# Attention rows gathered by tile into a ring of 80 and read by slot registers, weighed out of place by ScalarE, with residuals streamed

## The edit

The attention layers gather one tile once (782, of which 12 come row by row from SyncE) into a ring of 80 places and three behind it. The step's place in the ring is a number computed at the start of the kernel and loaded into registers by the engine that weighs. The weighed rows go to a tile of their own, `weighed`, of 16 places with fixed addresses, which TensorE reads. The logit columns of tiles are copied into a ring of their own; a window of 16 tiles is turned on TensorE and spread over the steps by a matmul with 0/1 matrices (`twice`) that are read from DRAM for each batch. The residual rows are read block by block from DRAM in place of a tile in SBUF, and written back where a later layer needs them.

```diff
-GRING = GV * UG
+GRING = 5 * UG
+FILL_SEMS = 6
...
+BY_DVE = ()
...
-                gather_rows(pool, rows, W4, table, rows_src, step_done, GRING)
+                for k in range(KG):
+                    for t in range(filled(k - 1), filled(k)):
+                        if t in GAT_OWN_TILES:
+                            continue
+                        if t >= GRING:
+                            pool.wait_ge(step_done, min(t - GRING + NB, LIVE))
+                        nc.gpsimd.indirect_dma_start(
+                            out=rows[:, t % GRING, :], out_offset=None, in_=table,
+                            in_offset=bass.IndirectOffsetOnAxis(ap=index[:, t:t + 1], axis=0),
+                        ).then_inc(slot_full[k % FILL_SEMS], 16)
...
+        def rows_of(eng, regs, steps):
+
+            eng.load(regs, slots[0:1, steps.start:steps.stop])
+            return [rows[:, bass.ds(nc.s_assert_within(eng.snap(r), 0, GRING + GAT_OWN_PLACES - 1,
+                                                       skip_runtime_bounds_check_because=why_slot), 1),
+                         :].rearrange("p o w -> p (o w)") for r in regs]
...
                     for s in range(UG):
-                        if s < live(k) and s not in by_pool(k):
+                        if s % half == 0:
+                            weights_of_half(k, s // half)
+                        if s % 4 == 0:
+                            steps = rows_of(act, regs, range(k * UG + s, k * UG + s + 4))
+                        if s in by_act(k):
+                            if k:
+                                act.wait_ge(step_done, (k - 1) * UG + s + 1)
                             for h in range(H):
-                                a = step_heads(k, s)[:, h, 0:DH]
-                                ins = nc.scalar.mul(a, a, ex[:, k % GV, s, h:h + 1])
+                                ins = nc.scalar.mul(step_heads(weighed[:, s, :])[:, h, 0:DH], step_heads(steps[s % 4])[:, h, 0:DH],
+                                                    ex[:, k % GV, s, h:h + 1])
                             ins.then_inc(scaled, 1)
...
+                def window(k):
+
+                    dve.load(window_reg, windows[0:1, k:k + 1])
+                    at = nc.s_assert_within(dve.snap(window_reg[0]), 0, GRING - 1, skip_runtime_bounds_check_because=why_slot)
+                    view = el_ring[:, bass.ds(at, UG), :].rearrange("p t h -> p (t h)")
+                    dve.lower_ap(view)
+                    return view
+
+                def frame(k, view):
+                    dve.wait_ge(el_filled, k + 1)
+                    if k:
+                        dve.wait_ge(window_done, k)
+                    nc.vector.tensor_copy(el_window[:].rearrange("p t h -> p (t h)"), view).then_inc(el_framed, 1)
+
+                def copy_window(k):
+                    dve.wait_ge(window_done, k + 1)
+                    nc.vector.tensor_copy(el_tiles[:], el_t).then_inc(window_read, 1)
...
                     rescale(k, acc[0])
                     accumulate(k, 0, acc[0])
-                    if n:
-                        within_rows(n)
                     accumulate(k, 1, acc[1])
+                    if n:
+                        at = window(n)
+                        fill(n)
+                        frame(n, at)
+                    accumulate(k, 2, acc[2])
                     if k != KG - 2:
                         one_hots(k, 1)
+                    accumulate(k, 3, acc[3])
+                    if n:
+                        copy_window(n)
+                    acc = accs(k, 1)
+                    accumulate(k, 4, acc[0])
+                    if n:
+                        within_rows(n)
...
                     if n:
                         edge_sums(n)
                         logits(n)
-                    accumulate(k, 10, acc[2])
-                    if n and n + 1 < KG:
-                        logit_parts(n + 1)
                     accumulate(k, 11, acc[3])
...
+                def el_of_edges(k):
+                    pe.wait_ge(flags[k % GV], k // GV * 80 + 80)
+                    pe.wait_ge(window_read, k + 1)
+                    nc.tensor.matmul(el_s, el_tiles[:], twice[:, k % GV, :], start=True, stop=True)
+                    nc.tensor.matmul(el_t, twice[:, k % GV, :], el_tiles[:], start=True, stop=True).then_inc(elt_done, 1)
...
-                        nc.tensor.matmul(ps[j % banks][:, 0:W4], hot[:, j, :], step_rows(k, j),
+                        nc.tensor.matmul(ps[j % banks][:, 0:W4], hot[:, j, :], weighed[:, j, :],
                                          start=True, stop=True).then_inc(step_done, 1)
...
+            def residual_in(self, sp, i):
...
+                of = (x2_dram, h_dram)[n]
+                sp.dma_start(self.res[:, i % RES, :], of[i * P:(i + 1) * P, :]).then_inc(self.res_in[i % RES], 16)
```

More of the change, by code:

```diff
@@ L64 @@
 PLACES = OWN_PLACES + ACT_PLACES
[L65 to L72, removed]
+GAT_OWN_TILE = 62
+GAT_OWN_TILES = tuple(range(GAT_OWN_TILE - 1, T - 1, GAT_OWN_TILE))
+GAT_OWN_PLACES = 3
 LIVE = T + NB - 1
@@ L82, in live, with by_dve, weighed_before, by_act @@
     return min(UG, LIVE - k * UG)
+BY_DVE = ()
 def by_pool(k):
     return tuple(j for j in BY_POOL if k in SHARED and j < live(k))
[L90 to L99, removed]
+def by_dve(k):
+    return tuple(j for j in BY_DVE if k not in SHARED and j < live(k))
+def weighed_before(k, j, engine):
+    whole = sum(len(engine(q)) for q in range(k))
+    return whole + sum(1 for i in engine(k) if i <= j)
+def by_act(k):
+    return tuple(j for j in range(live(k)) if j not in by_pool(k) and j not in by_dve(k))
 def block_at(s):
@@ L473, in _, with own_place @@
                                                        op0=ALU.mult, op1=ALU.add))
-                def own_place(stride, at, places, first):
+                def own_place(slots, stride, at, places, first):
                     quotient(groups_of, tile, stride)
@@ L661, in place_of @@
         return nc.s_assert_within(r, 0, top, skip_runtime_bounds_check_because=why_place)
-    slot_full = [nc.alloc_semaphore(name=f"slot_full{j}") for j in range(max(GRING, TRING))]
+    slot_full = [nc.alloc_semaphore(name=f"slot_full{j}") for j in range(TRING)]
     used = [0] * len(slot_full)
[L666 to L678, removed]
     U8 = 8
@@ L684, in build @@
     why_row = "row numbers are made from src and etype as the gathers' are"
-    why_slot = "slots are numbers modulo TRING, or one of the places behind the ring"
+    why_slot = "slots are numbers modulo the ring, or one of the places behind it"
     def ask_rows(eng, of, numbers, lo, hi, load, flat, size, last, place, full):
@@ L733, in _ @@
                         continue
-                    if fetch and t == TRING // 2:
+                    if fetch and not kept and t == TRING // 2:
                         pool.wait_ge(index_in, 16)
@@ L738, in _ @@
                         pool.wait_ge(step_done, min(t - TRING + NB, S))
-                    at = (first_tiles if fetch and t < TRING // 2 else index)[:, t:t + 1]
+                    at = (first_tiles if fetch and not kept and t < TRING // 2 else index)[:, t:t + 1]
                     nc.gpsimd.indirect_dma_start(
@@ L747, in _ @@
                 if fetch:
-                    half = TRING // 2
                     sp.dma_start(slots[:], slot_dram).then_inc(slots_in, 16)
-                    sp.dma_start(index[:, half:SP_], index_dram[:, half:SP_]).then_inc(index_in, 16)
+                    if not kept:
+                        sp.dma_start(index[:], index_dram).then_inc(index_in, 16)
                 after.sp_first(sp)
@@ L1384, in __init__ @@
                 self.stored = [sem(f"stored_n{m}{u}") for u in range(OUTS)]
+                self.res_in = [sem(f"res_in_n{m}{u}") for u in range(RES)]
+                self.kept = [sem(f"kept_n{m}{u}") for u in range(RES)]
             def act_first(self, act):
@@ L1496, in sp @@
                 sp.dma_start(to, self.ob[:, i % OUTS]).then_inc(self.stored[i % OUTS], 16)
+            def sp(self, sp, k):
+                joined, asked, taken = (BATCH_OF.get(k - q) for q in (KEPT_BEHIND, ASKED_BEHIND, BEHIND))
+                if joined is not None and n == 0:
+                    self.keep(sp, joined)
+                if asked is not None:
+                    self.residual_in(sp, asked)
+                if taken is not None:
+                    self.store(sp, taken)
             def dve_last(self, dve):
@@ L1535, in __init__ @@
             self.stored = [sem(f"stored_l3{u}") for u in range(LAST_OUTS)]
+            self.res_in = [sem(f"res_in_l3{u}") for u in range(LAST_RES)]
+            self.kept = [sem(f"kept_l3{u}") for u in range(2)]
         def act_first(self, act):
@@ L1651, in store, with residual_in, keep @@
             sp.dma_start(to, self.ob[:, j % LAST_OUTS]).then_inc(self.stored[j % LAST_OUTS], 16)
-        def sp(self, sp, k):
-            i = BATCH_OF.get(k)
```

(119 more changed lines are left out.)

440 lines of the change are left out of this document (244 added, 196 removed).

## The computation

```python
def _gat_layer(h, W, al, ar, src, dst, residual):
    feat = (h @ W).reshape(N, H, D)
    el = jnp.sum(feat * al[None], axis=-1)
    er = jnp.sum(feat * ar[None], axis=-1)
    e = leaky_relu(el[src] + er[dst], 0.2)
    m = segment_max(e, dst)
    ex = jnp.exp(e - m[dst])
    den = segment_sum(ex, dst)
    msg = (ex / maximum(den[dst], 1e-9))[:, :, None] * feat[src]
    out = segment_sum(msg, dst)
    if residual:
        out = out + h.reshape(N, H, D)
    return relu(out)

x = layernorm(x + rgcn(x))          # 8 relations, type and source choose a row
x = layernorm(x + sage(x))
x = layernorm(x + gat(gat(gat(x, True), True), False))
x = layernorm(x + gcn(x))
```

## Baseline

| what | value |
| --- | --- |
| median of three runs | 6625.03 us |
| the profiled execution, its span | 6614.6 us |
| TensorE busy | 4712.8 us (71%) |
| VectorE busy | 4461.7 us (67%) |
| ScalarE busy | 2870.3 us (43%) |
| GpSimd busy | 4598.7 us (70%) |
| the attention gathers, first to last issue | 2403.8 to 5588.8 us |
| DMA moved | 865.75 MB, mean 131 GB/s |

### Its profile

The page is one execution under the profiler, slowest core; times in us unless marked ns, Lnnn a source line. Parts: engine busy times, 40 slices in busy tenths (PEclk is TensorE's granted clock), DMA queues, the critical chain, the costliest instruction groups (busy, mean ns, idle before and its releaser), DMA issues. The chain is left out here.

```text
span 6614.6 us, 117207 instructions
## 1 busy us (share of the span) xinstructions
PE 4712.8 (71%) x16844; PEld 2802.5 (42%) x16844; DVE 4461.7 (67%) x11717; ACT 2870.3 (43%) x11409; POOL 4598.7 (70%) x4869
## 2 busy tenths in 40 slices
PE   9977777767776757777775777775676777667666
PEld 4445555543333334444443444443444444334333
DVE  5145656555555578888886888886888888555555
ACT  3310000000000058888875888885788887000000
POOL 0057777767777637777777777777777777677776
PEclk9988888878888777888786887877787788777777
DMA  6544444433333345555545555555555554344443
GB/s 204 154 145 123 123 124 122 122 108 109 109 109 109 105 149 140 145 142 142 145 110 139 142 145 142 142 144 147 136 142 143 143 140 115 103 116 116 116 116 107
DMA packets 450780, 865.75 MB, mean 131 GB/s; under 512 B 126844, under 2 KB 277269, under 8 KB 450040
## 3 DMA queue, kind: packets, MB, share of 16 engines
q0 software_dynamic: 227728, 627.54, 35.1%
q1 hardware_dynamic: 178574, 192.30, 9.4%
q10 hardware_dynamic: 43738, 38.42, 1.9%
HBM read 755.74 MB, written 102.10 MB: 130 GB/s over the span
## 5 line engine op out<-in xcount | busy, mean ns | idle before, releaser
L675 POOL DMA_INDIRECT rows_a<-table,rows_src x2454 | 2349.0, 957 | 874.4 <-issue 525.7
L895 PE MATMUL ps<-rows_a,hot_a 128*128 x4980 | 1841.4, 493 | 787.3 <-DMA rows_a<-table,rows_tile_a 418.9
L2084 ACT ACTIVATE rows_a<-rows_a,ex_a 128x64 f32<-128x64 f32 x9588 | 2320.9, 336 | 0.0
L2161 PE MATMUL ps<-rows_a,hot_a 128*128 128x260 f32 x4908 | 1815.6, 490 | 160.6 <-DVE agg L1993 147.5
L810 DVE TENSOR_TENSOR agg<-agg,ps 128x256 f32 (+1 forms) x2490 | 1045.0, 420 | 1203.7 <-PE ps L895 1137.4
L740 POOL DMA_INDIRECT rows_a<-table,rows_tile_a x1460 | 1383.8, 948 | 445.4 <-issue 241.0
L895 PEld LDWEIGHTS ps<-rows_a,hot_a 128*128 128x128 f32 x4980 | 1019.8, 235 | 1535.9 <-DVE agg L810 846.0
L1993 DVE TENSOR_TENSOR agg<-agg,ps 128x260 f32 x2490 | 1037.7, 417 | 320.6 <-PE ps L2161 135.9
L2161 PEld LDWEIGHTS ps<-rows_a,hot_a 128*128 128x128 f32 x4908 | 974.9, 230 | 450.3 <-issue 346.3
L740 POOL DMA_INDIRECT rows_a<-table,row x759 | 720.4, 949 | 231.6 <-issue 157.2
L2096 PE MATMUL ps<-ident,el_a 128*64 128x128 f32 x156 | 57.6, 369 | 517.2 <-DVE fac_a L1980 503.5
(11 more groups left out here) (349 smaller groups left out, 4150.7 us busy)
## 6 DMA issues: line engine op xcount, KB each, us to landing
rows_a<-table SPq DMA_DIRECT2D x6528, 1.0 KB
dstt_a<-dloc_dram SPq DMA_DIRECT2D x156, 512.0 KB
own_a<-table SPq DMA_DIRECT2D x4608, 1.0 KB
table<-ob SPq DMA_DIRECT2D x48, 1024.0 KB, 4.5
rows_a<-table,rows_src POOLq DMA_INDIRECT x2454
rows_a<-table ACTq DMA_DIRECT2D x2304, 1.0 KB
rows_a<-table,rows_tile_a POOLq DMA_INDIRECT x1460, 3.2
table<-ob_n SPq DMA_DIRECT2D x98, 130.0 KB, 2.9
```

The costliest lines, as they stand in the source:

```text
L675: nc.gpsimd.indirect_dma_start(out=rows[:, n % ring, 0:width], out_offset=None, in_=table, in_offset=bass.IndirectOffsetOnAxis(ap=index[:, ...
L895: nc.tensor.matmul(ps[n % banks][:, 0:width], hot[:, m % nbuf, j, :], mine[n % 4], start=True, stop=True).then_inc(step_done, 1)
L2084: ins = nc.scalar.mul(a, a, ex[:, k % GV, s, h:h + 1])
L2161: nc.tensor.matmul(ps[j % banks][:, 0:W4], hot[:, j, :], step_rows(k, j), start=True, stop=True).then_inc(step_done, 1)
```

## Timing with the edit

New time over old: 1.058, so slower.

The changed kernel takes 7010.23 us (median of four runs, 7002.88 to 7020.21) against 6625.14 us (median of four), a ratio of 1.058 with a 95% interval of 1.057 to 1.060. It is slower by 385 us, and 6515 us was predicted.

The account below looks back on a forecast made before the run. The prediction took GpSimd's gathers to set the pace in the attention layers. Batches of 19.0 us instead of 19.5 save 80 us over 156 batches, layer ends 30 us: 6625 - 110 = 6515 us, range 6430 to 6650.

Parts of the forecast that it names:

- GpSimd never stops, so it sets the pace: Attention layers: GpSimd's gathers bound the batch; 48 fewer of 1.25 us in three layers are 180 us, giving 6445 us.
- almost all the idle time is issue: GpSimd in the attention layers: idle time beside its 2,454 gathers of 957 ns each is nearly all issue.
- Four to five small operations, 0.8 us a batch: VectorE: further copies of logit columns, framed window and its PSUM copy add about 0.8 us; batch 19.0 us, not 18.4.
- assumed slack: VectorE in each batch: busy 16 to 17 us plus its order of waits, leaving hardly a microsecond after the added operations.
- The 3.1 us of ScalarE's wait should take the waits: ScalarE, 16.4 us work per batch: its 3.1 us wait absorbs one copy, four register loads and waits for weighed places.
- Addresses from registers may cost ScalarE 3.7 us a batch: Rival, ScalarE's 64 multiplications: 20.1 us a batch instead of 16.4, ScalarE sets the pace, 6720 us; slower overall had 0.20.
- The layer's end comes some 10 us sooner after its last gather: End of each attention layer: logits are read half a batch later, saving 30 us more in all.

## Review

### Why the prediction was wrong

The prediction gave 6515 us with a range of 6430 to 6650, a gain; measured were 7010 us against 6625 us, a loss of 385 us.

The main cause of the loss is a wait that the prediction's sum did not hold. With two output buffers in place of four and the store of a finished block asked for one batch later, ScalarE stood for that store in most batches, 295 us in the first two layers, and in the third layer this closed a loop with TensorE. Asking for the store one batch sooner and turning the last layer's blocks five steps later brought 7010 us to 6668 us, 342 of the 385 us. That no gain was left even then has another cause: the round of small steps between VectorE and TensorE, not the gathers, set the pace, and the change put new links into it: with two of them left out as well the time fell by another 194 us.

**"GpSimd never stops, so it sets the pace": wrong, and this is the step that failed first.** GpSimd issued a gather each 1.26 us without a wait of over 0.3 us, and that was taken for proof that the gathers bound the attention layers, with 180 us to be had from 144 gathers fewer. The row for it was also read too strongly: "almost all the idle time is issue", where the page has 525.7 of 874.4 us as issue, and 200 of 556 gathers of the first layer waited up to 0.3 us for a place. With 147 gathers left out of the kernel before and nothing else changed it took 6600 us against 6614 us, 15 us less. The round of VectorE and TensorE needed 19.6 us a batch for itself, and 15.7 gathers of 1.25 us need 19.7 us, nearly the same. A look at the other side was there to be had: ScalarE waited 3.1 us of each batch for logits, and it waits for them just as long with fewer gathers. There was next to nothing to win before the consumer got shorter.

**"Four to five small operations, 0.8 us a batch": the mechanism was named, its price was not.** The cost was counted as VectorE's busy time against an assumed slack. But the new window of logits stands inside the round: copy on VectorE, transpose on TensorE, copy, two multiplications, then scans. With only the copy of the turned window and the two multiplications left out, in the kernel with the store sooner and the turn later, the time fell from 6668 to 6474 us, 1.24 us for each batch; VectorE's copy itself is 0.28 us, and VectorE's wait for the second of the two fp32 multiplications 0.84 us (29.4 us over 35 batches). The granted clock has a part in it as well, for at a like clock the median batch became 1.0 us shorter; batches at the low clock also grew fewer, 5 of 90 in place of 28.

**"The 3.1 us of ScalarE's wait should take the waits": wrong, and it holds the largest single piece.** The prediction spoke of waits for weighed places and of register loads, and passed over two lines of the diff: output buffers from 4 to 2, and the store asked for later. In 700 us of the first layer ScalarE stood 27 times for a store to land, 4.0 us each, in the middle of its sixteen steps, and TensorE waited 41 us for weighed rows. The store itself was as quick as before, about 3 us; it was asked for too late. The constant that asks for the store one batch sooner, alone, brought 7010 down to 6780 us. The Trainium skill has the pattern in "Perfetto Trace Analysis", section "Identifying Performance Opportunities": the same gap again and again, on an engine that should be full, can mean that buffers are too few. The trace agrees, with 27 such waits in 700 us that go when a third buffer is added (6904 us). But the late store is no cause by itself: two buffers and late stores in the kernel before cost 12 us (6632 against 6620 us), since ScalarE only waited for the store in place of waiting for logits. That TensorE's 3.4 us of waiting per batch in that kernel is what made it tolerant is an argument, which no run isolates.

**The third layer, not spoken of by itself, lost most: 235 of the 404 us between the profiled executions.** There TensorE turns a finished block at step 4 and waits for ScalarE's output copy first, so late store, turn, logits and exponentials made one closed loop of 26 to 27 us a batch, and 23.1 us with the store in time. With the turn moved to step 9 as well, the median batch took 19.9 us, and 6780 us became 6668 us.

**"Addresses from registers may cost ScalarE 3.7 us a batch": this rival, forecast at 6720 us, did not come about.** 32 multiplications take 7.74 us before and 7.75 us after, and the idle time ahead of them that no other engine explains, register loads among it, is 49.0 us in all, 0.3 us a batch. That it named the slower side was luck: the time went elsewhere.

**"The layer's end comes some 10 us sooner after its last gather": it did not.** From the third layer's last gather to its last sum it was 47 us before and 112 us after, and still 107 us with the store in time; the gathers run further ahead in the longer ring, and the sums follow at the pace of the round.

Taken together, the change put more steps, and waits of ScalarE and TensorE on each other, into a round between three engines that already set the pace, to relieve an engine that did not set it alone. With the store sooner (231 us), the turn later (111 us) and the two links left out (194 us), the kernel takes 6474 us, 2.2% under the 6616 us of the kernel before. The last 194 us are a bound and no mend, as the links do needed work.

### What to carry to other kernels

An engine that never pauses may be matched by the ones that it feeds: before its work is cut, leave a part of it out and look whether the time follows. Where engines hand small steps to each other in a fixed order, count each new link at its full latency with its waits and not at its busy time. When a change shrinks buffers to make room, follow each release (the store, when it is asked for, when it lands) to the engine that waits for it; whether the wait costs anything depends on the slack that the rest of the change leaves.

### What the runs showed of the hardware

- A store of a 128x260 block from SyncE landed 2.9 us after its issue in the median of the kernel before. In the changed kernel, where SyncE asks for more transfers just ahead of it, ScalarE went on 3.2 us (2.7 to 4.2) after the issue: the store was hardly slower, and the time of asking made the wait.
- ScalarE's multiplications of 128x64 run at 0.242 us each in a row of 32 (7.75 us), with addresses from registers as with fixed ones (7.74 us).
- A round between TensorE and VectorE goes with the granted clock: in the changed kernel with the store in time, 19.3 us a batch at 1.00 and 22 us at a mean of 0.61, with TensorE busy 13.5 and 18.6 us. The kernel before, in which TensorE waited 3.4 us of each batch for VectorE, had medians of 19.7 us at clocks of 0.82 to 0.84 and 20.1 us at 0.74 to 0.76.
- GpSimd's indirect gathers of 128 rows took 957 ns before and 958 ns after, with 0.30 us between two of them where no place was awaited (108.5 us in 356 gathers before).
